# Whole-tile residual loads and four chunk buffers in the last stage of a sandwich layer

## The diff under test

The x chunks are no longer loaded with the f chunks. Tiles 0 and 1 of `x1_scr` are loaded whole into `xb`, which is idle in this stage, ahead of the weight product; tile t + 2 is loaded whole after the last chunk of tile t. All four `p3b` buffers now hold f, the f loads and the output stores use four semaphores each, and the add waits for a store of some chunks earlier than before. The order of f load, add and output store on SyncE stays.

```diff
+        t_x1pf = [None] * TT
+        W("sync", [t_p1v, t_p1a, t_x1store[TT - 1]] + [t_n2_tok[TT - 1], t_rs2_tok[TT - 1] if TT >= 2 else None])
+        for tpf in range(min(2, TT)):
+            t_x1pf[tpf] = DMA("sync", f"x1i{tpf % 2}", lambda s, tpf=tpf: s.dma_start(
+                out=xb[tpf % 2][:, :], in_=x1_scr[P * tpf:P * tpf + P, :]))
...
-                        par = i3 % 2
-                        xbuf = p3b[par]
-                        fbuf = p3b[2 + par]
-                        war = [t_p1v, t_p1a, t_x1store[TT - 1], t_frow_all]
-                        if i3 >= 2:
-                            war.append(p3_stt[i3 - 2])
+                        sl = i3 % 4
+                        fbuf = p3b[sl]
+                        war = [t_frow_all]
+                        if i3 >= 4:
+                            war.append(p3_stt[i3 - 4])
+                        else:
+                            war += [t_p1v, t_p1a]
                         W("sync", war)
-                        t_x1l = DMA("sync", f"x1i{par}", lambda s, t_i=t_i, pc=pc, xbuf=xbuf: s.dma_start(
-                            out=xbuf[:, :], in_=x1_scr[P * t_i:P * t_i + P, 512 * pc:512 * pc + 512]))
-                        t_fl = DMA("sync", f"fi{par}", lambda s, t_i=t_i, pc=pc, fbuf=fbuf: s.dma_start(
+                        t_fl = DMA("sync", f"fi{sl}", lambda s, t_i=t_i, pc=pc, fbuf=fbuf: s.dma_start(
                             out=fbuf[:, :], in_=f_scr[P * t_i:P * t_i + P, 512 * pc:512 * pc + 512]))
...
-                        yw = []
-                        if i3 >= 2:
-                            yw.append(p3_yst[i3 - 2])
+                        yw = [t_x1pf[t_i], t_lnf]
+                        if i3 >= 8:
+                            rec_y = pr.dsems[f"yo{(i3 - 8) % 4}"]
+                            yw.append((rec_y[0], rec_y[1]))
...
-                        W("vector", [t_lnf, t_x1l] + yw)
-                        p3_stt[i3] = E("vector", lambda v, t_i=t_i, pc=pc, xbuf=xbuf, fbuf=fbuf: v.scalar_tensor_tensor(
-                            out=ya[:, 512 * pc:512 * pc + 512], in0=xbuf[:, :], scalar=nall[:, t_i:t_i + 1], op0=OP.add,
-                            in1=fbuf[:, :], op1=OP.add))
+                        W("vector", yw)
+                        p3_stt[i3] = E("vector", lambda v, t_i=t_i, pc=pc, fbuf=fbuf: v.scalar_tensor_tensor(
+                            out=ya[:, 512 * pc:512 * pc + 512], in0=xb[t_i % 2][:, 512 * pc:512 * pc + 512],
+                            scalar=nall[:, t_i:t_i + 1], op0=OP.add, in1=fbuf[:, :], op1=OP.add))
                         W("sync", [p3_stt[i3]])
-                        p3_yst[i3] = DMA("sync", f"yo{par}", lambda s, t_i=t_i, pc=pc: s.dma_start(
+                        p3_yst[i3] = DMA("sync", f"yo{i3 % 4}", lambda s, t_i=t_i, pc=pc: s.dma_start(
                             out=y_out[P * t_i:P * t_i + P, 512 * pc:512 * pc + 512], in_=ya[:, 512 * pc:512 * pc + 512]))
...
+                    if t_i + 2 < TT:
+                        W("sync", [p3_stt[t_i * 8 + 7]])
+                        t_x1pf[t_i + 2] = DMA("sync", f"x1i{t_i % 2}", lambda s, t_i=t_i: s.dma_start(
+                            out=xb[t_i % 2][:, :], in_=x1_scr[P * (t_i + 2):P * (t_i + 2) + P, :]))
```

More of the change, by code:

```diff
@@ L952, in build_nc @@
                         stf["_lnf"] = t_lnf
-                        yw = []
-                        if i3 >= 2:
-                            yw.append(p3_yst[i3 - 2])
+                        yw = [t_x1pf[t_i], t_lnf]
+                        if i3 >= 8:
+                            rec_y = pr.dsems[f"yo{(i3 - 8) % 4}"]
+                            yw.append((rec_y[0], rec_y[1]))
                         if i3 == 0:
                             yw.append(t_p1v)
-                        W("vector", [t_lnf, t_x1l] + yw)
-                        p3_stt[i3] = E("vector", lambda v, t_i=t_i, pc=pc, xbuf=xbuf, fbuf=fbuf: v.scalar_tensor_tensor(
-                            out=ya[:, 512 * pc:512 * pc + 512], in0=xbuf[:, :], scalar=nall[:, t_i:t_i + 1], op0=OP.add,
-                            in1=fbuf[:, :], op1=OP.add))
+                        W("vector", yw)
+                        p3_stt[i3] = E("vector", lambda v, t_i=t_i, pc=pc, fbuf=fbuf: v.scalar_tensor_tensor(
+                            out=ya[:, 512 * pc:512 * pc + 512], in0=xb[t_i % 2][:, 512 * pc:512 * pc + 512],
+                            scalar=nall[:, t_i:t_i + 1], op0=OP.add, in1=fbuf[:, :], op1=OP.add))
                         W("sync", [p3_stt[i3]])
-                        p3_yst[i3] = DMA("sync", f"yo{par}", lambda s, t_i=t_i, pc=pc: s.dma_start(
+                        p3_yst[i3] = DMA("sync", f"yo{i3 % 4}", lambda s, t_i=t_i, pc=pc: s.dma_start(
                             out=y_out[P * t_i:P * t_i + P, 512 * pc:512 * pc + 512], in_=ya[:, 512 * pc:512 * pc + 512]))
-        W("sync", [p3_yst[TT * 8 - 1], p3_yst[TT * 8 - 2]])
+                    if t_i + 2 < TT:
+                        W("sync", [p3_stt[t_i * 8 + 7]])
+                        t_x1pf[t_i + 2] = DMA("sync", f"x1i{t_i % 2}", lambda s, t_i=t_i: s.dma_start(
+                            out=xb[t_i % 2][:, :], in_=x1_scr[P * (t_i + 2):P * (t_i + 2) + P, :]))
+        t_yo_all = [(pr.dsems[k][0], pr.dsems[k][1]) for k in pr.dsems if k.startswith("yo")]
+        W("sync", t_yo_all)
         for cm in reversed(ps_cms2):
```

## What the kernel has to compute

```python
n = 2 * L                                   # L = 4096, K: a state-space kernel of length L
y = irfft(rfft(LN(u), n) * rfft(K, n), n)[..., :L] + D[0] * LN(u)
x = u + LN(y)                               # residual 1
f = LN(x) @ kernel + bias + lora_delta      # kernel 4096 x 4096
x = x + LN(f)                               # residual 2, the output
```

## Where the time went without the edit

| | |
|---|---|
| time, median of 2 runs | 1932.54 us (1922.5 to 1942.57) |
| profiled execution, its own time | 1930.59 us |
| its span on the slowest core (others from 1904.6) | 1928.1 us |
| PE busy | 931.6 us (48%) |
| VectorE busy | 438.7 us (23%) |
| ScalarE busy | 309.7 us (16%) |
| chain that ended last: PE at the weight product | 23% |
| chain that ended last: the f load of the last stage | 15% |
| mean busy share of the DMA engines, last quarter of the span | 3 to 5 tenths |

### Its profile

The page is one execution under the profiler, slowest core; times in us unless marked ns, Lnnn a source line. Parts: engine busy times, 40 slices in busy tenths (PEclk is TensorE's granted clock), DMA queues, the critical chain, the costliest instruction groups (busy, mean ns, idle before and its releaser), DMA issues.

```text
span 1928.1 us, 14025 instructions; the slowest of 8 cores (1904.6 to 1928.1 us)
## 1 busy us (share of the span) xinstructions
PE 931.6 (48%) x4229; PEld 417.8 (22%) x4229; DVE 438.7 (23%) x826; ACT 309.7 (16%) x434; POOL 167.4 (9%) x313
## 2 busy tenths in 40 slices
PE   5350000456855775685999999899860000000000
PEld 1000000233433333342443343344320000000000
DVE  1332641344354345422001101110101011101110
ACT  2400000422332233311001101110101111111111
POOL 0011011000000000000222222222210000000000
PEclk9999999968767876786998999899985555555555
DMA  0002455221122022102655655565544433343333
GB/s 7 1 9 47 84 76 95 85 88 44 44 88 88 1 88 88 44 1 57 89 92 101 104 74 103 101 102 80 99 78 107 107 104 104 104 114 104 104 104 104
DMA packets 90780, 149.87 MB, mean 78 GB/s; under 512 B 19415, under 2 KB 52744, under 8 KB 87840
## 3 DMA queue, kind: packets, MB, share of 16 engines
q0 software_dynamic: 41248, 45.82, 17.9%
q1 hardware_dynamic: 49458, 103.15, 17.3%
HBM read 137.08 MB, written 52.23 MB: 98 GB/s over the span
## 4 chain that ended last, share of the span: by engine, by line
PE 44%; DMA 23%; DVE 15%; issue 7%; ACT 6%; SPq 3%; DVEq 1%; POOL 1%; ACTq 0%; POOLq 0%
PE pffn L896 23%; DMA p3b<-f_scr 15%; PE pconv L763 13%; ACT p3b L950 3%; DVE ya L959 3%; DMA f_scr<-fstage 2%; DVE xb L794 2%; DVE trv L801 2%; PE pax L834 2%; PE ptrb L823 2%; DMA trv<-lora_a 2%; DMA n1b<-lora_b 1%; DVE n2fm L827 1%; SPq L945 1%; SPq L963 1%
## 5 line engine op out<-in xcount | busy, mean ns | idle before, releaser
L896 PE MATMUL pffn<-wbuf,n2fm 128*128 128x512 bf16 x2048 | 458.5, 387 | 2.9 <-DMA wbuf<-wk 2.9
L763 PE MATMUL pconv<-tband,xfmt 128*128 128x512 bf16 x1152 | 263.8, 393 | 5.1 <-DVE ya L770 3.7
L896 PEld LDWEIGHTS pffn<-wbuf,n2fm 128*128 128x128 bf16 x2048 | 202.8, 100 | 258.6 <-issue 28.1
L891 POOL DMA_DIRECT2D wbuf<-wk x256 | 135.2, 529 | 955.0 <-PE pffn L896 944.8
L913 DVE TENSOR_SCALAR_CACHE_REDUCE fstage<-pffn 128x512 f32<-128x512 f32 x64 | 44.3, 692 | 491.5 <-PE pffn L902 475.2
L763 PEld LDWEIGHTS pconv<-tband,xfmt 128*128 128x128 bf16 x1152 | 115.0, 101 | 151.3 <-issue 25.9
L959 DVE SCALAR_TENSOR_TENSOR ya<-p3b,nall 128x512 f32<-128x512 f32 x64 | 48.1, 751 | 414.0 <-ACT p3b L950 414.0
L917 ACT ACTIVATE tra<-fstage 128x512 bf16<-128x512 f32 x64 | 40.3, 629 | 518.2 <-DVE fstage L913 514.2
L950 ACT ACTIVATE p3b<-p3b,stf_nbias,stf_rstd 128x512 f32<-128x512 f32 x64 | 52.0, 812 | 404.7 <-DMA p3b<-f_scr 404.7
L738 PE MATMUL ptrb<-idsb,n1b 128*128 128x128 bf16 x128 | 12.3, 273 | 168.1 <-ACT n1b L723 116.5
L775 ACT ACTIVATE tra<-ya 128x512 bf16<-128x512 f32 x64 | 40.3, 629 | 178.0 <-DVE ya L770 175.3
(11 more groups left out here) (232 smaller groups left out, 603.7 us busy)
## 6 DMA issues: line engine op xcount, KB each, us to landing
wbuf<-wk POOLq DMA_DIRECT2D x256, 128.0 KB, 3.0
xb<-u SPq DMA_DIRECT2D x8, 2048.0 KB, 8.0
x_scr<-xb SPq DMA_DIRECT2D x8, 2048.0 KB, 7.3
f_scr<-fstage SPq DMA_DIRECT2D x64, 256.0 KB, 2.5
p3b<-x_scr SPq DMA_DIRECT2D x64, 256.0 KB, 3.3
p3b<-f_scr SPq DMA_DIRECT2D x64, 256.0 KB, 4.2
y<-ya SPq DMA_DIRECT2D x64, 256.0 KB, 2.2
n1b<-lora_b POOLq DMA_DIRECT2D x16, 256.0 KB, 4.0
```

Source lines behind the costliest of these rows:

```text
L763: tg = E("tensor", lambda t, g=g, ij=ij, j0=j0: t.matmul(out=pconv[g % 3][:, :], lhsT=xfmt[:, 128 * ij:128 * ij + 128], rhs=tband[:, j0:j0 ...
L891: t_wload[kg] = DMA("gpsimd", f"wload{kg % 4}", lambda g, f=f, oc=oc, kg=kg: g.dma_start(out=wbuf[kg % 4][:, :], in_=wk[128 * f:128 * f + ...
L896: tlast = E("tensor", lambda t, f=f, t2=t2, kg=kg: t.matmul(out=pffn[t2][:, :], lhsT=bass.AP(n2fm, TOK * f + P * t2, [[FC * TOK, P], [1, P]]),
```

## On the chip

Faster: a run takes 2.0% less time than it did.

| | before | after |
|---|---|---|
| time, median | 1922.58 us (10 runs) | 1881.5 us (11 runs) |
| ratio after to before, 95% interval | | 0.9799 (0.9749 to 0.9849) |
| profiled execution, its own time | 1930.59 us | 1873.39 us |
| its span on the slowest core | 1928.1 us | 1871.9 us |
| first add to last add of the last stage, mean of 8 cores | 477.9 us | 424.4 us |

The account below looks back on a forecast made before the run. The prediction took the serial chunks at the kernel's end, with the f load as longest link, as the bound. From 1932.5 us it took 112 for x loads and added 42 for tile changes: 1862.5 us, range 1815 to 1905.

Parts of the forecast that it names:

- the x load left the serial path of every chunk: Last stage: each chunk sheds the x load's 0.37 us of issue and its 256 KB ahead of the f load.
- estimate of 3.0 us for f alone: Last stage: an f load without x ahead of it was put at 3.0 us, against 4.4 on the chain.
- Four buffers alone buy nothing: Last stage: chunks still do not overlap, since SyncE waits for the add and issues the store before the next f load.
- About 7 us lost at each of six tile changes: Last stage: a 2 MB x load ahead of the f store lengthens each tile change by about 7 us, 42 us in all.
- the f store queue behind the load: Tile changes: the 2.5 us store queuing behind the 8.0 us load of 2 MB was the condition for about 7 us each.
- The early 4 MB cost nothing: Weight products: the other two x tiles load there at no cost or a few microseconds; the opposing case said 16 us.
- the gain per chunk: Last stage: 0.37 + 1.4 = about 1.75 us saved per chunk, 112 us over 64 chunks.
- The base: Whole kernel: the time before the change from which the sum starts, 1932.5 us.
- faster by over 2%: Whole kernel: chance 0.76 for this outcome, against 0.21 for within 2% and 0.03 for slower by over 2%.

## Review

### Why the prediction was right, and where its sum was off

**The main cause: the x load left the serial path of every chunk.** The last stage runs its 64 chunks strictly one after another, and the f load is the longest part of each. Loaded without the x load just ahead of it, f lands in a median of 3.1 us on the slowest core in place of 4.2, and with the issue of the x load gone as well the step from chunk to chunk fell from 7.37 to 5.81 us (mean of eight cores). With the x load put back ahead of every f load in place of the whole-tile loads, and all four buffers kept, f took 3.8 us, the step 7.08, and the ratio to the kernel before is 1.0051 (0.9973 to 1.0129): the gain is gone, against 0.9799 with the change. That part of the prediction was right, and its estimate of 3.0 us for f alone was close to the 3.1 us measured.

**Four buffers alone buy nothing: right.** SyncE still waits for the add before it issues the next f load. With the x load back and four buffers kept nothing of the gain is left, as said. With the whole-tile x loads and only two buffers the ratio is 0.9875 (0.9824 to 0.9926), so that most of it stays; the last stage was 430.9 us long with two and 424.4 with four, and whether the buffers are worth these 6.5 us beside the whole-tile loads is within the noise of the ratios.

**About 7 us lost at each of six tile changes: right in size, its reason not borne out.** A tile change with a 2 MB load takes 15.18 us, the one without 7.76, so the load costs 7.4 us, and six of them 44.5 us against the 42 forecast. The prediction had the f store queue behind the load. But with the loads issued by GpSimd's queue instead, the tile change still took 15.02 us and the store, in another queue, 9.5 us to land: the loss does not need one queue. What costs the time is that 2 MB occupy the DMA engines for 8.4 us at the one moment when all engines wait for a small transfer. With the loads left out, the tile change took 7.99 us; with the same bytes in pieces of 256 KB, each behind an f load that was already under way, it took 8.23 us, and the ratio fell to 0.9711. So of the 46.9 us that the six loads cost, all but 16.8 go when the same bytes come in small pieces at another place. Which rule shares the engines between the two queues stays open: a store of 2 KB rows moved about as many packets as the load of 16 KB rows beside it (88 to 90 in 4 us), but beside loads of 2 KB rows the f load, issued after them, moved none for four microseconds and only then as many as they (65 to 67).

**The early 4 MB cost nothing: right.** The waits of the weight product for its weights grew from 2.9 to 7.2 us in the traces, but that stage took 541.5 us in both (mean of the cores).

**The term that was mis-sized is the gain per chunk.** The prediction took 1.75 us, 112 us in all. In the trace that it read, the core that it read from (core 3) has a mean step of 7.44 us, and after the change 5.79: 1.65 us, near the estimate. But over all cores of the same two traces the step fell by 1.56 us, and beside another execution, that of the kernel with x put back (7.08 us a step), by only 1.27. Then 63 x 1.27 = 80 us, less 44.5 at the tile changes, leaves 35.5, which is what the last stage gives (460.0 with x put back, 424.4 with the change, so 35.6 us) and about what the ratio shows (2.0% of 1922.58 us is 38 us). So the mechanism was right, but the net gain is 41 us by the medians, not the forecast 70: the wait of one core in one execution was taken for that of the kernel.

The base was high as well: 1932.54 us from two runs, 1922.58 us from ten. The time after, 1881.5 us, lies 19 us above the forecast and inside the range; that it is not 29 us above it is luck, since the high base took back 10 of the 29 us by which the gain was too large. Whether the kernel became faster by over 2%, for which the chance was put at 0.76, is not decided: the interval reaches from 1.5 to 2.5%.

### What to carry to other kernels

In a stage that waits for one small load per step, count what is issued ahead of that load: the gain here came from the traffic moved out of its way, not from more buffers, since one in-order queue that waits for the result before it issues the next load cannot run ahead. A large prefetch belongs where no engine is waiting for a small transfer; here another queue did not protect that transfer (15.02 us a tile change in place of 15.18), while pieces issued behind it cost little (0.27 us a step). And read the size of a per-step gain from all cores, and where there are any from several executions, not from the slowest core of one.

### What the hardware showed unexpectedly

A 256 KB store that landed within 2.2 us with the 2 MB loads left out took 9.5 us beside a 2 MB load, though the two stood in different queues.

With x and f loaded in pairs the steps alternate: on core 3 of the kernel before, the steps to even chunks take 8.27 us and those to odd ones 6.82, on core 2 it is 6.96 and 8.18, and the other cores follow the same pattern, odd cores like core 3 and even ones like core 2. With the pairs put back after the change, all cores but core 0 show it again. With f alone the two kinds differ by at most 0.51 us (core 6: 5.65 and 6.16). Why was not tested.
